# A recommendation tower on one core: twelve tables by one-hot columns for every block, and a ring of six groups of gathered rows

## What was changed

Twelve tables in place of ten or eleven are looked up by one-hot columns, for all four blocks, and fourteen gathered in place of sixteen or fifteen. The ring of gathered rows has six groups in place of ten.

```diff
-ONEHOT = [3, 4, 9, 13, 14, 17, 20, 21, 22, 23, 24]
-LOOKUPS = (10, 10, 11, 11)
+ONEHOT = [3, 4, 9, 13, 14, 17, 20, 21, 22, 23, 24, 25]
+LOOKUPS = (12, 12, 12, 12)
 ALWAYS, MOST = min(LOOKUPS), max(LOOKUPS)
...
-ROWS_RING = 10
+ROWS_RING = 6
```

## The computation

```python
e = jnp.stack([tbl_0[ids[:, 0]], ..., tbl_25[ids[:, 25]]], axis=1)      # 2048 x 26 x 128
all_emb = jnp.concatenate([bottom_output[:, None, :], e], axis=1)
gram = jnp.einsum('bfd,bgd->bfg', all_emb, all_emb)
z = gram[:, _TRIU_I, _TRIU_J]                                          # 351 pairs
h = jnp.concatenate([z, bottom_output], axis=1)
h = jnp.maximum(h @ W_top1 + b_top1, 0.0)                               # 479 -> 512
h = jnp.maximum(h @ W_top2 + b_top2, 0.0)                               # 512 -> 256
y = h @ W_top3
```

## Baseline

| | |
|---|---|
| time, median of 3 runs | 374.23 us (373.58 to 375.78) |
| the profiled execution, its own time | 371.77 us |
| its span in the trace | 370.0 us |
| mean granted clock of PE, share of full speed | 0.972 |
| busy: PE, POOL, DVE, ACT | 340.5, 259.7, 236.0, 230.5 us |
| chain that ended last | PE 69%, POOL 9%, DMA 6%, ACT 5%, issue 5%, DVE 4% |
| gathers | 248, 1034 ns each |

### Profiler output for the unedited kernel

How to read it: one execution, slowest core, us unless ns; L and a number is a source line. 1 busy time by engine, 2 the same in 40 slices (tenths; PEclk the granted TensorE clock), 3 DMA queues, 4 the chain that set the end, 5 groups by cost and what they waited for, 6 DMA issues and landing times.

```text
span 370.0 us, 8525 instructions
## 1 busy us (share of the span) xinstructions
PE 340.5 (92%) x3422; PEld 280.5 (76%) x3422; DVE 236.0 (64%) x312; ACT 230.5 (62%) x298; POOL 259.7 (70%) x261
## 2 busy tenths in 40 slices
PE   5899999999699999999999999599778996899996
PEld 5788888887687778788788878487666886677886
DVE  2999999999497769898789945133142232532452
ACT  2689898888497796499997933145522464223222
POOL 5777888877777777777878777777777777772010
PEclk9699999999699999999999999899999999899999
DMA  6976787665958779988758629533586425314200
GB/s 180 248 216 203 205 248 213 190 196 164 314 117 254 199 244 349 283 233 250 228 145 258 183 84 326 196 81 80 160 253 247 119 70 159 90 53 105 67 19 2
DMA packets 48391, 66.86 MB, mean 181 GB/s; under 512 B 15861, under 2 KB 34847, under 8 KB 47840
## 3 DMA queue, kind: packets, MB, share of 16 engines
q1 hardware_dynamic: 40024, 49.32, 43.9%
q0 software_dynamic: 8064, 16.31, 15.8%
q10 hardware_dynamic: 264, 0.69, 0.6%
HBM read 52.36 MB, written 13.93 MB: 179 GB/s over the span
## 4 chain that ended last, share of the span: by engine, by line
PE 69%; POOL 9%; DMA 6%; ACT 5%; issue 5%; DVE 4%; SPq 1%; ACTq 0%; DVEq 0%
PE acc L624 21%; PE acc L625 21%; POOL rows L591 9%; PE gram L655 8%; PE turned L637 6%; PE acc L660 4%; PE acc L662 4%; PE acc L661 4%; DMA rows<-in_tbl,index 2%; DMA wanted<-in_onehot_ids 2%; DVE onehot L899 2%; ACT features L741 1%; ACT h L769 1%; ACT staged L823 1%; DVE pairs_lo L956 1%
## 5 line engine op out<-in xcount | busy, mean ns | idle before, releaser
L591 POOL DMA_INDIRECT rows<-in_tbl,index x248 | 256.4, 1034 | 77.9 <-issue 74.7
L899 DVE TENSOR_SCALAR onehot<-wanted,row_number 125x1029 fp32r<-125x1029 int32 (+3 forms) x137 | 151.0, 1150 | 19.5 <-PE acc L625 13.5
L624 PE MATMUL acc<-onehot,table_hi 125*128 125x512 f32 x336 | 136.6, 407 | 3.0 <-DVE table_lo L893 3.0
L625 PE MATMUL acc<-onehot,table_lo 125*128 125x512 f32 x288 | 115.6, 401 | 0.0
L624 PEld LDWEIGHTS acc<-onehot,table_hi 125*128 125x128 f32 x336 | 64.7, 193 | 17.8 <-DVE table_lo L893 3.2
L655 PEld LDWEIGHTS gram<-features 128*54 128x54 f32 x2048 | 59.2, 133 | 19.2 <-issue 16.2
L655 PE MATMUL gram<-features 128*54 128x52 f32 x2048 | 66.2, 219 | 7.8 <-DVE features L925 3.0
L625 PEld LDWEIGHTS acc<-onehot,table_lo 125*128 125x128 f32 x288 | 55.7, 193 | 12.4
L769 ACT ACTIVATE h<-wanted,row_number 125x1029 f32<-125x1029 int32 x42 | 48.8, 1162 | 22.0 <-PE acc L625 20.3
L637 PE MATMUL turned<-identity,rows 128*128 128x128 f32 x248 | 40.8, 289 | 10.8 <-DMA rows<-in_tbl,index 9.1
L772 ACT ACTIVATE onehot<-h,row_number 125x1029 fp32r<-125x1029 f32 x42 | 48.6, 1158 | 1.4
(11 more groups left out here) (49 smaller groups left out, 284.7 us busy)
## 6 DMA issues: line engine op xcount, KB each, us to landing
wanted<-in_onehot_ids SPq DMA_DIRECT2D x20, 514.5 KB, 4.8
parked<-staged SPq DMA_DIRECT2D x32, 256.0 KB, 4.1
table_raw<-in_tbl SPq DMA_DIRECT2D x17, 448.0 KB
looked<-parked SPq DMA_DIRECT2D x2, 2816.0 KB, 12.5
square<-products SPq DMA_DIRECT2D x62, 84.5 KB
rows<-in_tbl,index POOLq DMA_INDIRECT x248
looked<-parked SPq DMA_DIRECT2D x1, 2560.0 KB, 10.5
pairs<-in_tbl SPq DMA_DIRECT2D x3, 448.0 KB
```

Source lines behind the costliest of these rows:

```text
L591: pool.indirect_dma_start(out=rows[:, n % ROWS_RING, i, :], out_offset=None, in_=gathered[f], in_offset=bass.IndirectOffsetOnAxis(ap=index ...
L624: pe.matmul(to, table_hi[0:ROW_PARTS, v % HIGH_RING, c, :], of, start=(c == 0), stop=False)
L625: last = pe.matmul(to, raw_table(v, low=True)[0:ROW_PARTS, c, :], of, start=False, stop=(c == CHUNKS - 1))
L899: return dve.tensor_scalar(column[:, rows], ids_of(v, slice(0, ROW_PARTS))[:, rows], row_number[0:ROW_PARTS, c:c + 1], None, ALU.is_equal)
```

## Expected

PE, with DVE, bounds the kernel from 20 to 80 us, and POOL's gather chain causes waits late. Work of +19.5 us, less 9.1 us of waits and perhaps 3 us idle, nets about +8: 374.2 becomes 382 us, range 376 to 388.

## On the chip

Run time went up by 7.5%.

| | before | after |
|---|---|---|
| time, median | 374.12 us (372.67 to 375.78, 10 runs) | 401.62 us (400.4 to 405.67, 10 runs) |
| ratio to before | | 1.0753 (1.0712 to 1.0793) |
| span of the profiled execution | 370.0 us | 399.5 us |
| mean granted clock of PE | 0.972 | 0.957 |
| PE busy in all | 340.5 us | 362.0 us |

What follows compares the result with a forecast made beforehand.

Steps and rivals of the forecast that it cites:

- the 8 us that were forecast for the visits and what they save: Whole kernel: net of added visits, removed transposes and vanished PE idle time, about +8 us, 374.2 to 382 us.
- The price of the visits: Two visits added in the first phase, 15.8 us, and one among the products of block 1, 7 us.
- +19.5 us: PE's path: three added visits less 24 removed transposes, before any idle time is taken off.
- its terms of 15.8, 7 and 3.5 us: On PE: two first-phase visits add 15.8 us, one in block 1 adds 7, 24 transposes removed save 3.5.
- The other way that the forecast allowed for: All 15 us of late idle time goes and DVE's first-phase pace loosens by 5 us or more; time 372 us.
- The rows are there before it: Late run: POOL done about 31 us earlier, PE 19 us later; 9.1 us of waits and perhaps 3 us idle vanish.
- I count nothing for it: Six-group ring: POOL may stop once near 107 us, with some 12 us in hand; priced at nothing.
- The two amounts of its sum: PE's added work, +19.5 us, and idle time removed, 9.1 us of waits plus perhaps 3 us near them.

## Looking back

### Why the prediction was wrong

The main cause: the larger part of the 27.5 us, 18.4 us, is not added work but the place of the transposes of gathered rows ("turns") in PE's planned order. The other 9 us are near the 8 us that were forecast for the visits and what they save. The planner, `order()`, counts 24 gathers fewer and three visits (the looking up of a table for two blocks) more, and takes it that rows come earlier against PE's work. So it puts the turns of tiles 12 to 15 among the products of tiles 9 to 12. The rows came no earlier: the last gather started at 338.8 us, after 335.0 before. PE, which takes its steps in order, waited 18.1 us for rows in front of work that it could have done, and kept 51.2 us of work behind the last turn where it had 24.1. With the turns planned later and all else as after the change, the kernel took 383.17 us against 401.62. With the turns planned early in the kernel before the change, it took 395.67 us against 373.99.

The ring of gathered rows has a part in the size of this. Four kernels were run with twelve looked-up tables, and they differ only in the order and in the number of groups in the ring:

| time, us | six groups | nine groups |
|---|---|---|
| turns early, as planned | 401.62 | 389.56 |
| turns late | 383.17 | 382.39 |

The early turns cost 18.4 us with six groups and 7.2 us with nine. The smaller ring costs 12 us where turns are early and nothing clear of noise where they are late. So late turns alone take away the 18.4 us, and a larger ring alone 12 us of them.

Point by point:

- **The price of the visits: right.** The forecast was 15.8 us for two more of them, 32 matmuls each, in the first phase, and the first product starts 16.0 us later (111.4 us against 95.4). With the third visit less the transposes saved the sum was to be +19.5 us (its terms of 15.8, 7 and 3.5 us give 19.3). At the first product of tile 8, where all visits are over, it was 17.6 us in time and 18.2 us in PE's busy time (260.9 us up to there against 242.7). The other way that the forecast allowed for, a quicker pace of the visits by 5 us or more, did not come.
- **"The rows are there before it": the step that failed.** The forecast let POOL finish 31 us earlier because its gathers were fewer, and struck out PE's 9.1 us of waits for rows with 3 us more. But POOL stood 41.9 us at a full ring in 19 stops, where it had stood 0.6, and started its last gather 3.8 us later. (A group of gathered rows holds its place in the ring until PE has turned it; POOL waits when no place is free.) PE's waits doubled to 18.1 us.
- **The smaller ring: "I count nothing for it", from one stop near 107 us.** There were 16.1 us of stops between 60 and 120 us, 24.6 us from 120 to 260, and 1.2 us behind. The ring is not emptied at POOL's pace: where the planner isn't forced, it places at most one turn between two steps, and a visit is a step of 7.9 us. Still, the ring was not a cause by itself. With six groups in place of ten and nothing else changed, the kernel before took 374.03 us (ratio 0.9978, 0.9947 to 1.001).
- **The order was taken as given.** The forecast did not ask what `order()` would make of the new constants. No row of the profile before could show this; the generated order could.
- **The size.** With late turns the kernel takes 1.0218 of before (1.0169 to 1.0268), 383.17 us, and the forecast was 382. The two amounts of its sum are near there: PE's busy time is 17.6 us longer (358.1 less 340.5) where 19.5 were forecast, and its idle time 7.8 us shorter (21.7 for 29.5) where some 12 were. But its reason does not hold even there. POOL started its last gather at 341.1 us and not 31 us earlier, and no wait for rows is left because the turns stand late, not because the rows came early. That the total is so near is luck in part. For the kernel that was built only the direction, slower, was right: its 401.62 us lie 13.6 us above the end of the range, 388.

In the kernel after the change, the stretch of waiting was also slow: PE was granted 0.70 and 0.79 of full speed in the windows from 280 to 320 us, that is 20.5 us at the lower level, 1.2 GHz. It fell at 288 us, after 5 us in which PE had been busy for 2.67 and had waited 2.3 us for rows. It came back at 308 us, when PE was busy again after the longest wait, 8.8 us. With late turns the same windows show 1.00. The two profiled executions differ by 19.7 us (399.5 less 379.8): 15.8 us is idle time of PE (37.5 less 21.7) and 3.9 us its busy time (362.0 less 358.1), which went with the early turns. In the 20.5 us at the lower level PE was busy for 8.55 us; half of that is an estimate of what the clock cost, 4.3 us. The Trainium skill, "TensorE: Matmul & The Clock Gate", section "What's actually happening", says that "the default state is throttled, and activity releases the throttle"; the trace agrees, with the lower level in the stretch of waits and full speed when PE was busy again. The Trainium skill has in the same page, section "Step-by-step: what each phase is for", that matmuls stay in program order and only weight loads are pulled ahead; the trace agrees, as products whose features were ready stood behind a turn that waited 2.3 us.

What stays open: where the 7.8 us of idle time went that the kernel with late turns lacks. PE's waits for rows, 9.1 us before, are gone there; the others were not told apart. Why POOL's stops are so much longer with twelve looked-up tables (41.9 us against 4.4, both with six groups) is argued here from the order and not shown by a run of its own. Nor was it tried whether the planner needs both of its changes, the full ring and the slower pace of gathers. Either one alone puts the last turn before the products of tile 15, as `order()` shows, but neither was measured.

### What to carry to other kernels

Where a program plans one static order from estimated lengths, a change of constants is also a change of order. Generate both orders and compare them before pricing the work. In an in-order queue a step that waits for data holds up all the work behind it, ready or not, so read how much of PE's work stands behind the last arrival (here 24 against 51 us). And a producer with less to do ends earlier only if nothing stops it on the way: look at its ring, and at how often the consumer is scheduled to free a place.

### What the runs showed that I had not expected

- POOL's stops at a full ring are harmless by themselves. The kernel with late turns had the most of them (48.1 us) and no wait of PE for rows at all. With nine groups in place of six they were 18.5 us shorter, and the ratio went only from 1.0218 to 1.0216.
- The lower clock can last. In the kernel before with early turns, the clock was 0.50 and 0.55 from 260 to 300 us, while PE alternated between waits of up to 7.5 us and short work. PE was busy 22.56 us of those 40. A turn with its quarter of a tile's products shows the price: 32 matmuls of products took 1.74 us there, and 1.06 us at full speed in the kernel after.
- The order alone was worth more than the work. Moving the turns of four tiles touches no instruction's size and was worth 18.4 us, twice the 9 us by which the kernel with late turns is slower than the kernel before.
